# Gated cross-attention block with mixture of experts: preparation in another order, second batch's first layer norm on ScalarE, another step table

### What is the reference?

```python
def layernorm(x): return (x - mean(x)) / sqrt(var(x) + 1e-5)

q = layernorm(x) @ W_Q + b_Q                     # (4, 512, 128): 16 heads of 8
k = ctx @ W_K + b_K; v = ctx @ W_V + b_V         # (4, 77, 128)
sim  = where(key_padding_mask, lowest, q k^T / sqrt(8))
x = x + tanh(g_xattn) * (softmax(sim) @ v @ W_O + b_O)

f = layernorm(x)
rw = softmax over the two largest of (f @ Wr + expert_bias), 0 elsewhere   # 8 experts
y  = sum_e rw[e] * (silu(f @ Wg[e]) * (f @ Wu[e])) @ Wd[e]
y += (silu(f @ Sg) * (f @ Su)) @ Sd
x = x + tanh(g_ffn) * y
```

### What was edited?

1. VectorE builds four constants (TILE, SELE0, SELE, SEL) at the very start; the inverse mask INV is made by ScalarE; the layer norm of batch 0 goes ahead of the mask's arithmetic, and its four tiles are interleaved with it.
2. TensorE puts the key bias ahead of the keys. The first head group's query and keys are built first, and VectorE builds that group's key operand in one instruction (`first_keys`). The first three maxima run before the fourth group's query; the context of batches 0 and 1 comes after the first four maxima, and that of batches 2 and 3 on TensorE after the last maximum, on ScalarE after step 1's exponential.
3. The layer norm of batch 1 is applied by ScalarE, with a shift that GpSimd computes.
4. The maxima's rows are copied in two halves of the head groups, and the first two steps wait for the first half alone.
5. STEP and MAX_RUN hold other steps; some spins are fewer, some elsewhere.

```diff
-MAX_RUN = [[], [0, 3, 4, 5, 0], [0, 3, 3, 3, 0, 2, 1], [1, 3, 3, 2, 1, 0, 2]]
+MAX_RUN = [[], [0, 3, 4, 5, 0], [0, 3, 3, 2, 1, 3, 0], [2, 1, 3, 1, 3, 0, 2]]
 STEP = {
-    "k": [None, 1, 2, 13],
-    "kx": [None, 1, 3, 13],
-    "vr": [1, 1, 8, 15],
+    "k": [None, 1, 1, 13],
+    "kx": [None, 1, 2, 13],
+    "vr": [1, 1, 7, 16],
...
-    "inverse": [11, 20, 31, 39],
-    "project": [14, 24, 35, 45],
-    "ln2": [15, 32, 38, 46],
+    "inverse": [12, 21, 31, 39],
+    "project": [14, 23, 38, 45],
+    "ln2": [15, 30, 39, 47],
...
 # GpSimd
-            for b in range(1, B):
+            mixing(1)
+            pool.wait_ge(rs1_ready, 2)
+            step(pool.tensor_tensor(SHIFT[:], MV1[:, 1, :, 0], RS1[:, 1], ALU.mult))
+            pool.tensor_tensor(SHIFT[:], SHIFT[:], MINUS[:], ALU.mult).then_inc(shift_ready, 1)
+            for b in range(2, B):
                 mixing(b)
+            (memset of KX's padding, which stood at the start before)
 # ScalarE
+            act.activation(INV[:], MASK8[:], ACT.Copy).then_inc(inv_ready, 1)
             first_rstd(0)
...
+            xnt(0)
             first_context()
-            xnt(0)
-            keys_high(0)
             first_queries(0)
+            keys_high(0)
+            first_rstd(1)
+            first_queries(1)
             kx(0)
-            first_rstd(1)
-            for g in range(1, G):
-                first_queries(g)
+            first_queries(2)
+            first_queries(3)
+            act.wait_ge(shift_ready, 1)
+            for t in range(NT):
+                act.activation(XN[:, 1, t], X[:, 1, t], ACT.Identity, scale=RS1[:, 1, t:t + 1], bias=SHIFT[:, t:t + 1]).then_inc(xn1_ready, 1)
             context(0)
...
             indicator(0)
-            context(1)
...
+                if now == 1:
+                    context(1)
 # VectorE
+            def first_keys():
+                v.tensor_tensor(KX[0:KR, 0, 0:GK].rearrange("p (h k) -> p h k", h=HG), KS[:, 0, 0].bitcast(F32).unsqueeze(1).to_broadcast([KR, HG, LK]),
+                                MK[:].unsqueeze(2).to_broadcast([KR, HG, LK]), ALU.mult).then_inc(kx0_ready, 1)
...
-            ln1_apply(0)
-            keys_k(0)
             ln1_stats(1)
             first_queries(0)
+            keys_k(0)
+            first_keys()
             for n in range(3 * NT):
                 maximum(0, n)
...
-                if n == 2:
-                    ln1_apply(1)
 # TensorE
-            spin(acc[1], 17)
-            first_context()
+            spin(acc[1], 10)
+            key_bias(0)
             t1(0)
             spin(dring[2], 2)
-            keys_k(0)
-            for g in range(G):
-                first_queries(g)
-            pe.wait_ge(mix_ready, 1)
-            context(0)
-            spin(dring[2], 5)
-            pe.wait_ge(kx_ready, HG)
+            first_context()
+            first_queries(0)
+            keys_k(0)
+            first_queries(1)
+            first_queries(2)
+            pe.wait_ge(kx0_ready, 1)
+            pe.wait_ge(q0l_ready, 1)
             for n in range(3 * NT):
+                if n == 3:
+                    first_queries(3)
+                if n == NT:
+                    pe.wait_ge(mix_ready, 1)
+                    context(0)
+                    spin(sring[0], 4)
+                    pe.wait_ge(kx_ready, HG)
+                    pe.wait_ge(q0l_ready, 3)
+                if n == 6:
+                    spin(sring[1], 3)
+                    t1(1)
...
                 maximum(0, n)
+                if n == CTX_AT:
+                    context(1)
...
-            pe.wait_ge(m_ready, ROWS_DONE[0])
             for now in range(CHUNKS + FFN + LAG):
                     if now == 0:
+                        pe.wait_ge(rows0_ready, NT)
+                    if now == 2:
+                        pe.wait_ge(m_ready, ROWS_DONE[0])
```

More of the change, by code:

```diff
@@ L71 @@
 LAG = 2
+CTX_AT = 11
+SPINS = 1
 CHUNKS = CH * B
 FFN = FC * B
-MAX_RUN = [[], [0, 3, 4, 5, 0], [0, 3, 3, 3, 0, 2, 1], [1, 3, 3, 2, 1, 0, 2]]
+MAX_RUN = [[], [0, 3, 4, 5, 0], [0, 3, 3, 2, 1, 3, 0], [2, 1, 3, 1, 3, 0, 2]]
 IN_DRAM = 2
@@ L99 @@
 STEP = {
-    "ln1_stats": [None, None, 0, 5],
+    "ln1_stats": [None, None, 0, 6],
     "ln1_apply": [None, None, 1, 7],
-    "t1": [None, None, 3, 11],
+    "t1": [None, None, 3, 12],
     "xnt": [None, None, 3, 12],
     "q": [None, None, 4, 13],
-    "qh": [None, None, 3, 13],
+    "qh": [None, None, 4, 12],
     "ql": [None, None, 5, 13],
-    "k": [None, 1, 2, 13],
-    "kx": [None, 1, 3, 13],
-    "vr": [1, 1, 8, 15],
+    "k": [None, 1, 1, 13],
+    "kx": [None, 1, 2, 13],
+    "vr": [1, 1, 7, 16],
     "den": [None, None, None, 14],
-    "mx": [None, 2, 10, 20],
-    "split_max": [None, 5, 16, 28],
-    "mt": [None, 7, 18, 28],
-    "inverse": [11, 20, 31, 39],
-    "normalise": [13, 23, 34, 39],
-    "project": [14, 24, 35, 45],
-    "residual": [14, 25, 37, 45],
-    "ln2": [15, 32, 38, 46],
-    "t2": [17, 30, 41, 49],
[L120 to L127, removed]
+    "mx": [None, 2, 10, 19],
+    "split_max": [None, 5, 17, 26],
+    "mt": [None, 7, 18, 27],
+    "inverse": [12, 21, 31, 39],
+    "normalise": [13, 23, 32, 38],
+    "project": [14, 23, 38, 45],
+    "residual": [14, 24, 36, 44],
+    "ln2": [15, 30, 39, 47],
+    "t2": [17, 30, 41, 49],
+    "x2h": [17, 29, 42, 49],
+    "x2l": [17, 30, 42, 49],
+    "logits": [19, 33, 43, 50],
+    "sum": [19, 35, 43, 50],
+    "first_pick": [19, 35, 43, 50],
+    "pick": [20, 37, 43, 50],
+    "rt": [26, 42, 49, 54],
+    "ind": [None, 2, 8],
     "wo": [1],
@@ L258, in build @@
         VE1 = sb("VE1", [P, B, NT]); RS1 = sb("RS1", [P, B, NT])
+        SHIFT = sb("SHIFT", [P, NT])
         XN = sb("XN", [P, 2, NT, D]); XNT = sb("XNT", [D, 2, S])
@@ L451, in _ @@
             pool.wait_ge(prep, PREP_RV)
+            pool.wait_ge(inv_ready, 1)
             step(pool.tensor_tensor(AI[:, :, 1], ID[0:LK, 0:LK].unsqueeze(1).to_broadcast([LK, B, LK]), VE[:].unsqueeze(2).to_broadcast([LK, B, LK]), ALU.mult))
@@ L458, in mixing @@
                 pool.tensor_tensor(AI[:, b, 0], AI[:, b, 0], SPREAD[:, b], ALU.add).then_inc(mix_ready, 1)
-            for b in range(1, B):
+            mixing(1)
[3 more added lines that the diff above has]
+            for b in range(2, B):
                 mixing(b)
+            pad = KX[:].rearrange("p s (g c) -> p (s g) c", g=G)[:, :, GK:GS]
+            pool.memset(pad.bitcast(F32), 0.0).then_inc(const_ready, 1)
             step(pool.memset(BD[:], 1.0))
@@ L533, in _ @@
             pool.wait_ge(const_ready, CONST_RANK)
+            pool.wait_ge(mhl_ready, 1)
             denominators(0)
@@ L536, in _ @@
             rstd(MV1, VE1, RS1, 2, rs1_ready)
-            pool.wait_ge(xn_ready, NT * 3)
+            pool.wait_ge(xn_ready, NT * 2)
             denominators(1)
@@ L584, in _ @@
             act.activation(GSEL[:], ID[0:G, 0:G].unsqueeze(2).to_broadcast([G, G, LK]), ACT.Copy).then_inc(gsel_ready, 1)
+            act.wait_ge(d_mask, 32)
+            act.activation(INV[:], MASK8[:], ACT.Copy).then_inc(inv_ready, 1)
             first_rstd(0)
@@ L644, in kx @@
                     act.wait_ge(s_done, CH * (b - QB + 1))
+                first = 1 if b == 0 else 0
                 for h in heads:
-                    act.activation(KX[0:KR, b % QB].rearrange("p (g c) -> p g c", g=G)[:, :, LK * h:LK * h + LK],
-                                   KS[:, b % 2].bitcast(F32), ACT.Copy, scale=MK[:, h:h + 1]).then_inc(kx_ready, 1)
+                    act.activation(KX[0:KR, b % QB].rearrange("p (g c) -> p g c", g=G)[:, first:, LK * h:LK * h + LK],
+                                   KS[:, b % 2, first:].bitcast(F32), ACT.Copy, scale=MK[:, h:h + 1]).then_inc(kx_ready, 1)
             def exp(n):
@@ L697, in max_rows, with first_rows @@
                                dring[ring_bank(DRAIN[("mt", b)])][MR * t:MR * t + MR, 0:P].unsqueeze(1).to_broadcast([MR, G, P]), ACT.Copy).then_inc(m_ready, 1)
+            def first_rows(pair, t):
+                groups = slice(2 * pair, 2 * pair + 2)
+                return act.activation(QX[KR:KR + MR, 0, groups, P * t:P * t + P],
+                                      dring[ring_bank(DRAIN[("mt", 0)])][MR * t:MR * t + MR, 0:P].unsqueeze(1).to_broadcast([MR, 2, P]), ACT.Copy)
+            act.wait_ge(filled, DRAIN[("mt", 0)] + 1)
             for t in range(ROWS[0]):
-                max_rows(0, t)
+                first_rows(0, t).then_inc(rows0_ready, 1)
+            for t in range(ROWS[0]):
+                first_rows(1, t).then_inc(m_ready, 1)
             def silu(n):
@@ L764, in ln1_stats, with ln1_apply @@
                 stats(X, ST1, MV1, b, var1_ready)
-            def ln1_apply(b):
+            def ln1_apply(b, tiles=range(NT)):
                 v.wait_ge(rs1_ready, b + 1)
@@ L769, in ln1_apply @@
                     v.wait_ge(t1_done, b - 1)
-                for t in range(NT):
+                for t in tiles:
```

(98 more changed lines are left out.)

26 lines of the change are left out of this document (5 added, 21 removed).

### What did one profiled run look like?

How to read it: one execution, slowest core, us unless ns; L and a number is a source line. 1 busy time by engine, 2 the same in 40 slices (tenths; PEclk the granted TensorE clock), 3 DMA queues, 4 the chain that set the end, 5 groups by cost and what they waited for, 6 DMA issues and landing times.

```text
span 156.4 us, 2743 instructions
## 1 busy us (share of the span) xinstructions
PE 147.2 (94%) x932; PEld 104.8 (67%) x932; DVE 110.7 (71%) x310; ACT 75.9 (49%) x135; POOL 48.8 (31%) x90
## 2 busy tenths in 40 slices
PE   5999999899999999989996999999999999999992
PEld 5964979786544657544542263368988898978892
DVE  1747599888996587978895166368888878765652
ACT  3338944674599667572737665372221332131310
POOL 7078100337504970304642003520284003500000
PEclk9999999999999999999999999999999999999999
DMA  3685002420043003400000750000840100100012
GB/s 109 166 226 145 13 0 52 101 50 6 4 105 92 0 6 84 101 17 0 6 0 4 170 98 4 0 0 4 192 81 2 67 0 2 52 19 0 0 69 67
DMA packets 9541, 8.27 MB, mean 53 GB/s; under 512 B 4291, under 2 KB 6455, under 8 KB 9527
## 3 DMA queue, kind: packets, MB, share of 16 engines
q1 hardware_dynamic: 8744, 7.85, 20.3%
q10 hardware_dynamic: 783, 0.25, 0.6%
HBM read 4.65 MB, written 1.08 MB: 37 GB/s over the span
## 4 chain that ended last, share of the span: by engine, by line
PE 78%; ACT 8%; DVE 8%; issue 2%; DMA 2%; DVEq 0%; ACTq 0%
PE acc L1149 12%; PE sring L1133 8%; PE dring L1187 8%; PE sring L1187 8%; PE dring L1115 6%; PE dring L1229 6%; PE acc L1229 4%; PE sring L1045 4%; PE post L1159 3%; PE dring L1103 3%; ACT QX L696 2%; ACT PROB L655 2%; DMA MASKT<-in_mask_BxS_bk 2%; PE dring L1095 2%; DVE MX L814 2%
## 5 line engine op out<-in xcount | busy, mean ns | idle before, releaser
L814 DVE TENSOR_REDUCE MX<-dring 128x6 f32<-128x462 f32 (+1 forms) x48 | 25.2, 577 | 5.6 <-PE dring L1115 5.5
L655 ACT ACTIVATE PROB<-sring 128x512 f32<-128x512 f32 (+1 forms) x40 | 22.9, 591 | 12.5 <-PE sring L1133 12.1
L706 ACT ACTIVATE XNT<-sring 128x512 f32<-128x512 f32 x20 | 11.8, 597 | 34.1 <-PE sring L1187 34.1
L1149 PE MATMUL acc<-PROB,VBD 128*32 128x512 f32 x192 | 25.0, 603 | 0.0
L1133 PE MATMUL sring<-QX,KX 128*128 128x512 f32 (+1 forms) x48 | 20.4, 469 | 2.9 <-ACT QX L696 2.0
L1133 PEld LDWEIGHTS sring<-QX,KX 128*128 128x128 f32 (+1 forms) x48 | 8.1, 186 | 21.4 <-issue 12.1
L1115 PE MATMUL dring<-KX,QX 96*128 96x308 f32 (+1 forms) x80 | 16.7, 314 | 0.7 <-DVE KS L797 0.3
L1115 PEld LDWEIGHTS dring<-KX,QX 96*128 96x128 f32 x80 | 12.8, 191 | 3.0 <-DVE MX L814 1.5
L496 POOL TENSOR_TENSOR EX<-EULER,DM 128x4 f32<-128x4 f32 x4 | 4.5, 1133 | 32.5 <-DVE DM L897 32.5
L974 DVE TENSOR_TENSOR PROB<-AR,dring 128x512 f32<-128x512 f32 x16 | 11.0, 686 | 0.6
L1229 PE MATMUL dring<-WDG,PROB 128*128 128x128 f32 x80 | 10.6, 276 | 0.0
(11 more groups left out here) (178 smaller groups left out, 308.7 us busy)
## 6 DMA issues: line engine op xcount, KB each, us to landing
QX<-rw_dram SPq DMA_DIRECT2D x4, 512.0 KB, 5.9
QX<-QH SPq DMA_DIRECT2D x24, 64.0 KB, 2.0
X<-in_x SPq DMA_DIRECT2D x4, 256.0 KB, 3.2
QX<-QL SPq DMA_DIRECT2D x12, 64.0 KB, 2.0
out<-XN SPq DMA_DIRECT2D x3, 256.0 KB, 2.0
WGU<-in_L_ffn_Wg SPq DMA_DIRECT2D x1, 256.0 KB, 4.3
WGU<-in_L_ffn_Wu SPq DMA_DIRECT2D x1, 256.0 KB, 4.3
WD<-in_L_ffn_Wd SPq DMA_DIRECT2D x1, 256.0 KB, 2.8
```

What stands on the lines that cost most here:

```text
L655: act.activation(PROB[0:rows, n % PR], sring[n % 2][0:rows, :], ACT.Exp, scale=DH ** -0.5).then_inc(exp_ready, 1)
L706: act.activation(SL[:, n % 2], sring[n % 2][:], ACT.Silu).then_inc(silu_ready, 1)
L814: v.tensor_reduce(MX[:, b, t, h0:h1], bank[:, 0:(h1 - h0) * LK].rearrange("p (h k) -> p h k", k=LK), AX.X, ALU.max).then_inc(drained, 1)
L1149: pe.matmul(bank[GR * k:GR * k + GR, :], VBD[0:rows, b % QB, c, half, at:at + GR], PROB[0:rows, (CH * b + i) % PR], start=(part == 0), sto ...
```

### How long did it take before?

| what | value |
|---|---|
| time, median of 3 runs | 158.22 us (158.19 to 158.5) |
| the profiled execution: time, span | 158.17 us, 156.4 us |
| TensorE matmuls (PE): busy, share of the span | 147.2 us, 94% |
| VectorE (DVE) | 110.7 us, 71% |
| ScalarE (ACT) | 75.9 us, 49% |
| GpSimd (POOL) | 48.8 us, 31% |
| chain that ended last | PE 78%, ACT 8%, DVE 8% |
| granted TensorE clock | full in every slice |

### What happened to the run time?

The edit saved 2.7% of the run time.

The changed kernel takes 153.69 us (median of 4 executions: 153.65, 153.68, 153.70 and 155.35) against 158.22 us before: 0.9728 of the time, 95% interval 0.9695 to 0.976, or 4.5 us less. The profiled execution took 153.65 us with a span of 151.9 us. Where executions of a kernel lie over 1.5% above its fastest, its ratio is formed without them.

| stretch | before | after | difference |
|---|---|---|---|
| to the first maximum's product | 16.70 | 12.55 | -4.15 |
| the 12 maxima, to the start of their split | 11.11 | 10.44 | -0.67 |
| split, transpose, copies, to the first score chunk | 2.55 | 2.09 | -0.46 |
| **first score chunk starts at** | **30.36** | **25.08** | **-5.28** |
| 40 score steps, to the first expert product | 70.44 | 70.76 | +0.32 |

What follows compares the result with a forecast made beforehand. The prediction took a chain across all engines in the preparation as the bound: 1.2 + 2.5 + 1.1 + 0.6 - 0.9 = 4.5 us at the first score, about 0.3 us lost behind, giving 154.0 us, between 152.0 and 156.3 us.

Steps and rivals of the forecast that it cites:

- one chain across the engines: Preparation, 30.36 us to the first score chunk: bounded by a chain across all engines; savings mostly move everything behind forward.
- The statistics start when the tokens land: VectorE's batch 0 statistics, at 5.48 us behind the mask's arithmetic, start when the tokens land: estimated 1.2 us earlier.
- One group's query ahead of the first maximum: Between transposed tokens and first maximum: one group's query and keys come first, ScalarE and VectorE copies then limit; 2.5 us saved.
- The second layer norm leaves VectorE: Amid the maxima: VectorE no longer applies the second layer norm, 1.11 us, counted as 1.1 us saved.
- new waits in the maxima: During the maxima: other groups' keys and queries arrive while they run, causing new waits; 0.9 us taken off.
- Halved copies: End of the preparation: the last copies, 0.71 us each, are halved for the first steps; some 0.6 us saved.
- 0.3 us lost behind: Behind the first score: about 0.3 us lost, as batch 1's queries have less lead and context copies move into steps.
- the step table counts as zero: Score steps: the other step table was counted as zero gain or loss.
- The other side: ScalarE's list delays batch 1's transposes, early steps wait, the table costs waits: 158.8 us; slower had chance 0.08.

### Why was the prediction right, and where its sizes were off?

The prediction was 154.0 us in a range from 152.0 to 156.3 us, with faster as by far the likeliest; the kernel took 153.69 us against 158.22 us.

The main cause, as forecast, is the shorter preparation: the first score chunk starts at 25.08 us instead of 30.36 us, 5.28 us earlier, and 4.5 us of that are left at the end of the span (151.9 us against 156.4 us). The new step table isn't the cause: with the old table put back alone, the work from the first score chunk to the end took 126.96 us, against 126.82 us with the new one.

*The preparation is one chain across the engines, and what is saved in it moves everything behind it forward.* Right in the main. With the mask arithmetic put back ahead of the first layer norm, the first maximum started 3.06 us later (the last normalised tile ended 2.28 us later, and TensorE then ran at the lower clock) and the span grew by 3.0 us. With the four queries put back ahead of the maxima, the maxima still took 10.39 us and caught nothing up, though the score steps behind them then took 70.03 us instead of 70.76 us; why is open.

*The statistics start when the tokens land, 1.2 us earlier.* 1.50 us, from 5.48 to 3.98 us. The prediction left out that their tiles, interleaved with the mask's arithmetic, also reach the transposed tokens sooner: from the statistics' start to the copy of the transposed tokens took 3.98 us instead of 4.47 us, another 0.49 us.

*One group's query ahead of the first maximum instead of four saves 2.5 us.* 2.16 us: from that copy to the first maximum took 4.59 us instead of 6.75 us. The limit was the one that the prediction named, copies on ScalarE and VectorE. This is read from the two traces; the run with the four queries put back ran at the lower clock until 13.90 us and can't price it. The prediction also read the 1.12 us of spins as spins and context together; the context was another 0.53 us.

*The second layer norm leaves VectorE, 1.1 us, but new waits in the maxima take 0.9 us.* The mechanism was right, the second size wasn't. Over the maxima VectorE's work fell from 10.39 to 9.46 us, 0.93 us, and its idle time grew from 0.69 to 0.95 us: the new waits took 0.26 us and not 0.9 us, so the maxima became 0.67 us shorter and not 0.2 us. The prediction took 2.0 us of idle time as what stood before the reductions; 1.88 us of that was the wait for the first product, most of it ahead of the maxima. Put back on VectorE alone, the layer norm took 1.49 us and the first score chunk came 1.42 us later: nearly all of it lay on the chain.

*Halved copies save 0.6 us.* 0.46 us. To the end of those that the first score chunk needs, the copies took 0.89 us instead of 1.42 us, 0.53 us less, and the transpose before them came 0.09 us sooner; but ten spin passes (products whose results nobody reads) ahead of the score chunk kept TensorE until 25.01 us, 0.19 us longer than the copies, which gave 0.16 us back.

The sum, 1.50 + 0.49 + 2.16 + 0.67 + 0.46, is 5.28 us where 4.5 us were forecast. Against it stands the term that was too small:

*0.3 us lost behind, and the step table counts as zero.* 0.78 us were lost, and the run with the old table put back splits them: with it the new preparation lost 0.92 us behind the first score chunk, 0.78 us in the score steps (71.22 us instead of 70.44 us) and 0.14 us in the experts (55.74 us instead of 55.60 us), and the new table gave 0.14 us of that back. So the 0.3 us should have been 0.9 us. The traces of the kernel before and of that run, which have the same table, show where the 0.78 us arise. At the first maximum of batch 1 TensorE waits 0.53 us for its keys instead of 0.31 us, and 0.26 us are lost by the next score chunk. At the first maximum of batch 2 it waits for the transfers of that batch's queries, of which SyncE, the engine that issues them, needs 5.91 us for the first eight instead of 4.94 us; the first maximum starts 0.09 us after the last of them has landed, 0.50 us more are lost there, and the distance stays about the same to the last score chunk. A shorter lead was thus the right idea, but of batch 1's keys and batch 2's queries and not of batch 1's queries. How the new table wins 0.46 us of this back wasn't tested.

The table's near zero was a balance, not an absence. It gains 0.46 us in the score steps and loses 0.32 us in the experts, because it moved GpSimd's residual bias of batch 3 by three steps, onto VectorE's first multiply by the routing weights, which took 1.68 us instead of 0.68 us and kept TensorE waiting for 1.01 us. With that one GpSimd instruction back at its old step, the experts took 55.12 us instead of 56.06 us, 0.48 us less even than before the change. So the table gains in both stretches, and one collision ate most of it.

The nearness of 153.69 us to 154.0 us is in part luck: the two errors, 0.78 us too little in front and 0.48 us too little behind, nearly cancelled, and three of the four executions took 153.65 to 153.70 us while the fourth, with the same code, took 155.35 us.

*The other side, 158.8 us by ScalarE's longer list delaying batch 1.* It did not come: ScalarE finished batch 1's layer norm at 16.37 us, and its transposes, at 17.29 us, stood between maxima during which VectorE was idle for 0.95 us in all.

### What carries over to other kernels?

When the start of a kernel is a chain across engines, order its work by the first consumer: build the smallest operand set with which the busiest later engine can begin, and let the rest arrive while it works. Then look at what that engine does besides, since it may all lie on the chain; here one layer norm, put back on that engine from a slower one, cost 1.4 us at the first score chunk and 1.1 us of the span. And after moving steps in a table, check each instruction whose duration changed without its shape changing: one GpSimd addition in the wrong place cost 0.94 us. Spins ahead of a chunk need the same look: ten passes outlasted the copies that the chunk waited for by 0.19 us.

### What did the runs show of the hardware that was not expected?

This faster preparation scatters more. The kernel before varied by 0.3 to 0.8 us between executions measured together (158.19 to 158.5 us, 158.25 to 159.02 us), the changed one by 1.7 us (153.65 to 155.35 us), and a version of it with nothing but one GpSimd instruction moved by 1.9 us (153.5 to 155.44 us). Two things that the old order hid are now on its chain.

One is TensorE's clock. In every trace the first products ran at half the later rate, and the moment at which the rate doubled differed. In the changed kernel's trace it came during the 10 opening spins, at 5.15 us, and the key bias behind them took 0.72 us; in the trace with the old step table it came at 10.89 us, that bias took 1.34 us and the first query 1.72 us instead of 1.07 us, though TensorE had been busy without a gap since 1.58 us. At those moments the spacing of the products halves (of the spins from 0.21 to 0.11 us in the former), and the first record of the granted clock in each trace, at the full level of 2.4 GHz, stands at the same moments. The views of the profile print 1.00 for the stretch before as well, as the page of the kernel before does, but the traces hold no record there, and the durations are those of the lower level. Over the six traces with 10 opening spins that first record stands between 5.07 and 13.90 us, and in the two with 17, the kernel before and the run with its spins put back, at 7.41 and 7.33 us. In two of the six the clock also fell back to 0.50, the level of 1.2 GHz, after TensorE had been partly idle (0.66 us busy of 2 us from 6 to 8 us with the mask arithmetic first, 0.46 us of 1 us from 5.5 to 6.5 us with the GpSimd instruction moved), and the same query took 1.49 and 1.94 us there. With the 17 opening spins put back the scatter fell to 0.4 us at a median of 155.27 us. Those spins held up the copy of the transposed tokens by about 1.0 us (9.67 us against 8.64 us with 10 spins, measured together), yet both traces reached the first score chunk together, at 26.78 and 26.77 us, because the one with 10 lost that time at the lower clock. The Trainium skill, "TensorE: Matmul & The Clock Gate", Part 1, says that the warm-up, the stretch at the lower clock at the start, varies from run to run; the traces here agree, with 1.07 to 1.94 us for that one query.

The other is the landing of the first tokens: the statistics of batch 0 now wait for them, and they started at 3.98 to 4.74 us in the six traces that begin with them, while in the old order they stood behind the mask's arithmetic at 5.48 us anyway.
